# Semaphore clears in the next stage, attention buffers set by head group, and the zero fill moved from the start to a later stage

### Which function is being tuned?

```python
x = x + 0.5 * _L0_ffn_ref(_layernorm(x), ...)   # FP4 quantised gate, up and down
x = x + _L0_attn_ref(_layernorm(x), ...)        # causal softmax, 16 heads of 8, and 8 recurrent steps
x = x + 0.5 * _L0_ffn_ref(_layernorm(x), ...)
x = x + 0.5 * _L1_ffn_ref(_layernorm(x), ...)   # 8 experts, top 2
x = x + _L1_attn_ref(_layernorm(x), ...)        # softmax, not causal
x = x + 0.5 * _L1_ffn_ref(_layernorm(x), ...)
x = x + 0.5 * _L2_ffn_ref(_layernorm(x), ...)   # 8 experts, top 2, and a shared one
x = x + _L2_attn_ref(_layernorm(x), ...)        # linear attention with rotary positions
x = x + 0.5 * _L2_ffn_ref(_layernorm(x), ...)
x = x + 0.5 * _L3_ffn_ref(_layernorm(x), ...)   # ternary weights
x = x + _L3_attn_ref(_layernorm(x), ...)        # linear attention
x = x + 0.5 * _L3_ffn_ref(_layernorm(x), ...)
```

### What does the change do?

Clears: a stage's semaphores are cleared by SyncE at the head of the next stage's block, and the block with the clears and its barrier are gone. Attention core: q_sb and k_sb are set in four parts, one per group of heads, each with its own signal; a first load waits for its own part; the k loads of the very first group are issued by ScalarE. Zero fill: it is issued by SyncE in the first feed-forward stage, after that stage's prefetch.

```diff
--- before.py
+++ after.py
@@ -32,6 +32,9 @@
 NEG = -1.0e30
 
 
+USED = []
+
+
 class Stage:
 
 
@@ -40,9 +43,10 @@
 
     def __init__(self, nc, name, prefetch=None):
         self.nc, self.name, self.stack, self.sems, self.prefetch = nc, name, ExitStack(), [], prefetch
+        self.counters = ExitStack()
 
     def sem(self, name):
-        s = self.stack.enter_context(self.nc.semaphore(f"{self.name}_{name}"))
+        s = self.counters.enter_context(self.nc.semaphore(f"{self.name}_{name}"))
         self.sems.append(s)
         return s
 
@@ -55,15 +59,18 @@
     @contextmanager
     def block(self):
         with self.nc.Block() as block:
+            @block.sync
+            def _(sp):
+                for before in USED:
+                    for s in before.sems:
+                        sp.sem_clear(s)
             yield block
             if self.prefetch:
                 block.sync(self.prefetch)
-        with self.nc.Block() as block:
-            @block.sync
-            def _(sp):
-                for s in self.sems:
-                    sp.sem_clear(s)
         self.stack.close()
+        for before in USED:
+            before.counters.close()
+        USED[:] = [self]
 
 
 class Chain:
@@ -1884,12 +1891,15 @@
         @block.sync
         def _(sp):
             sp.sem_inc(s_mst, 16)
-            sp.wait_ge(s_ones, 1)
-            sp.wait_ge(s_zero, 1)
 
             def load(b, hq):
                 sp.wait_ge(s_second, (b * GROUPS + hq + 1) * 2 * N2)
+                if b == 0:
+                    sp.wait_ge(s_zero, hq + 1)
+                    sp.wait_ge(s_ones, hq + 1)
                 for side, (dst, src) in enumerate(((q_sb, q_parts), (k_sb, k_parts))):
+                    if side and (b, hq) == (0, 0):
+                        continue
                     for r, pair in enumerate(PAIRS):
                         rows = src[pair[side], hq * GH * HD:(hq + 1) * GH * HD, bass.ds(b * SEQ, SEQ)]
                         rows = rows.rearrange("(h y d) t -> y d h t", y=2, d=HD)
@@ -1926,9 +1936,10 @@
 
         @block.gpsimd
         def _(p):
-            p.memset(q_sb[:], 0.0).then_inc(s_zero, 1)
+            for hq in range(GROUPS):
+                p.memset(q_sb[:, hq], 0.0).then_inc(s_zero, 1)
             p.memset(vals[:], 0.0).then_inc(s_zero, 1)
-            p.wait_ge(s_zero, 2)
+            p.wait_ge(s_zero, GROUPS + 1)
 
             def copy(b, hq):
                 p.wait_ge(s_weighed, (b * GROUPS + hq + 1) * N2)
@@ -1998,6 +2009,12 @@
         def _(a):
             a.sem_inc(s_exp, 2)
             a.sem_inc(s_moved, 1)
+            a.wait_ge(s_ones, 1)
+            for r, pair in enumerate(PAIRS):
+                rows = k_parts[pair[1], 0:GH * HD, 0:SEQ].rearrange("(h y d) t -> y d h t", y=2, d=HD)
+                for y in range(2):
+                    at = y * HALF + r * HD
+                    a.dma_start(k_sb[at:at + HD, 0], rows[y]).then_inc(s_loaded[0], 16)
 
             def emit(what, k, b, hq, bank):
                 n = b * GROUPS + hq
@@ -2016,7 +2033,8 @@
         def _(v):
             v.sem_inc(s_read, 2)
             v.sem_inc(s_normed, 1)
-            v.memset(k_sb, 1.0).then_inc(s_ones, 1)
+            for hq in range(GROUPS):
+                v.memset(k_sb[:, hq], 1.0).then_inc(s_ones, 1)
             v.memset(mx[:], -3.0e38).then_inc(s_low, 1)
             v.wait_ge(s_low, 1)
 
@@ -2461,6 +2479,7 @@
         slots = nc.dram_tensor("expert_rows", (SLOT_ROWS, ROW), F32).ap()
         ys = nc.dram_tensor("expert_out", (OUT_ROWS, P), F32).ap()
 
+        USED.clear()
         st = Stage(nc, "start")
         s_set = st.sem("set")
         with st.block() as block:
@@ -2474,8 +2493,6 @@
                 sp.dma_start(g.routes.table[:], d["route"]).then_inc(s_first, 16)
                 sp.wait_ge(s_first, 96)
                 sp.dma_start(g.x[:], d["x"].rearrange("b (n p) d -> p (b n) d", p=P)).then_inc(s_x, 16)
-                sp.wait_ge(s_set, 1)
-                sp.dma_start(slots.rearrange("(p n) w -> p n w", p=P), zero[:].unsqueeze(1).to_broadcast([P, SLOT_ROWS // P, ROW])).then_inc(g.s_clean, 16)
 
             @block.vector
             def _(v):
@@ -2495,7 +2512,10 @@
 
 
         ffn0_weights(nc, g, d, w0_up, w0_down, s_x)
-        ffn0_stage(nc, g, "ffn0_first", w0_up, w0_down, later("a0", pairs0))
+        def clean(sp):
+            loads(sp, "a0", pairs0)
+            sp.dma_start(slots.rearrange("(p n) w -> p n w", p=P), zero[:].unsqueeze(1).to_broadcast([P, SLOT_ROWS // P, ROW])).then_inc(g.s_clean, 16)
+        ffn0_stage(nc, g, "ffn0_first", w0_up, w0_down, clean)
         qkv_stage(nc, g, "qkv0", w_a0, (w_a0["g_attn"], w_a0["b_attn"]), q_parts, k_parts, values, [loaded["a0"]])
         core_stage(nc, g, "core0", True, q_parts, k_parts, m_dram, k_sb, values, att)
         finish0_stage(nc, g, "finish0", att, w_a0)
```

### What did one profiled run look like?

The page is one execution under the profiler, slowest core; times in us unless marked ns, Lnnn a source line. Parts: engine busy times, 40 slices in busy tenths (PEclk is TensorE's granted clock), DMA queues, the critical chain, the costliest instruction groups (busy, mean ns, idle before and its releaser), DMA issues. The chain is left out here.

```text
span 4673.0 us, 64885 instructions
## 1 busy us (share of the span) xinstructions
PE 3380.1 (72%) x19639; PEld 2054.8 (44%) x19639; DVE 2862.6 (61%) x6993; ACT 1833.6 (39%) x2613; POOL 1132.0 (24%) x1286
## 2 busy tenths in 40 slices
PE   0264699986655369579999962966967677897698
PEld 0143133332333258312222232865856566686587
DVE  0485688857668444579999944444555445554553
ACT  0012266653321125327777751531321233453254
POOL 0242100005334454100000016435530454100100
PEclk9976699997777579769999985987977788998799
DMA  9401101100000111210000003121220112000000
GB/s 152 56 0 41 50 27 28 31 2 0 0 18 0 50 50 49 91 36 23 23 17 23 9 30 110 49 75 35 60 62 0 50 55 78 1 0 1 0 0 18
DMA packets 178668, 163.52 MB, mean 35 GB/s; under 512 B 26640, under 2 KB 152144, under 8 KB 177488
## 3 DMA queue, kind: packets, MB, share of 16 engines
q1 hardware_dynamic: 161104, 124.27, 11.6%
q0 software_dynamic: 17280, 35.69, 2.3%
HBM read 88.33 MB, written 70.75 MB: 34 GB/s over the span
## 5 line engine op out<-in xcount | busy, mean ns | idle before, releaser
L2008 ACT ACTIVATE core_pr<-core_two 128x1024 f32<-128x1024 f32 (+3 forms) x896 | 794.5, 933 | 467.8 <-PE core_two L1976 466.9
L2033 DVE TENSOR_REDUCE core_mx<-core_one 128x1 f32<-128x512 f32 x1280 | 800.9, 683 | 28.6 <-PE core_one L1960 25.2
L1960 PE MATMUL core_one<-arena,core_q_sb 64*128 64x512 bf16 (+3 forms) x1792 | 548.7, 381 | 118.8 <-DMA core_q_sb<-core_q_sb 56.5
L1960 PEld LDWEIGHTS core_one<-arena,core_q_sb 64*128 64x128 bf16 x1792 | 140.4, 94 | 703.0 <-DVE core_mx L2033 526.2
L1987 PE MATMUL core_ps_o<-core_pr,core_vals 128*32 128x512 f32 (+3 forms) x3584 | 439.3, 562 | 1.6 <-ACT core_oT L2012 0.5
L1976 PE MATMUL core_two<-core_q_sb,arena 64*128 64x512 bf16 (+3 forms) x1792 | 362.6, 362 | 6.5 <-ACT core_pr L2008 5.5
L1935 POOL COPY core_vals<-arena 128x288 f32<-128x288 f32 x32 | 14.4, 453 | 1142.2 <-PE core_ps_o L1987 1142.1
L2030 DVE CUSTOM_DVE_ANT_0 core_junk<-core_one,behind 128x128 bf16<-128x128 f32 (+3 forms) x512 | 230.4, 486 | 63.8 <-PE core_one L1960 58.4
L370 POOL DMA_INDIRECT expert_out<-arena,moe_first_desti x142 | 143.8, 1013 | 173.1 <-ACT arena L576 142.9
L370 POOL DMA_INDIRECT expert_out<-arena,moe_second_desti x142 | 143.8, 1013 | 172.5 <-ACT arena L576 144.3
L495 PE MATMUL moe_second_bank<-arena 128*128 x1136 | 150.4, 275 | 1.5 <-ACT arena L576 1.5
(11 more groups left out here) (541 smaller groups left out, 7869.1 us busy)
## 6 DMA issues: line engine op xcount, KB each, us to landing
expert_rows<-zero SPq DMA_DIRECT2D x1, 19175.0 KB, 144.9
arena<-expert_rows SPq DMA_DIRECT2D x284, 65.0 KB, 1.8
arena<-expert_out SPq DMA_DIRECT2D x64, 256.0 KB, 4.0
core_q_sb<-q_parts SPq DMA_DIRECT2D x384, 32.0 KB
arena<-k_parts SPq DMA_DIRECT2D x384, 32.0 KB
arena<-in_m_up SPq DMA_DIRECT2D x16, 512.0 KB
q_parts<-qkv_parts SPq DMA_DIRECT2D x16, 384.0 KB, 2.6
k_parts<-qkv_parts SPq DMA_DIRECT2D x16, 384.0 KB, 3.1
```

Of the source, the lines that this page charges most:

```text
L1960: pe.matmul(one[bank][:, 0:width], q_sb[rows, hq, pair, qt * P:(qt + 1) * P], k_sb[rows, hq, pair, kc * CW:kc * CW + width], start=True, s ...
L2008: a.activation(pr[:, k % 2, hp, :, off:CW], two[hp][:, :, off:CW], ACT.Exp, scale=HD ** -0.5).then_inc(s_exp, 1)
L2033: v.tensor_reduce(mx[:, h * TPB + qt, kc:kc + 1], one[bank][:, 0:width], AX.X, ALU.max).then_inc(s_read, 1)
```

### What were the times without the change?

| | |
|---|---|
| median of three runs | 4672.98 us (4669.48 to 4672.99) |
| profiled execution: its time, its span | 4674.81 us, 4673.0 us |
| busy: PE, DVE, ACT, POOL | 72%, 61%, 39%, 24% of the span |
| `expert_rows<-zero`, one transfer of 19175 KB | 144.9 us from issue to landing |
| `x<-in_x`, issued at 5.95 us | 10.1 us from issue to landing |
| DMA share from 13.2 to 153.2 us; from 176 to 330 us | 1.27; 0.03 |
| `L1309`, weight loads; `L2388`, prefetches of the first feed-forward stage | first issues at 13.18 us; at 178.97 us |

### What happened to the run time?

Faster: a run takes 4.2% less time than it did.

The changed kernel takes 4473.24 us (4470.41 to 4475.48, four runs) and the kernel before, in the same rounds, 4671.23 us (4667.41 to 4672.99, four runs). The ratio is 0.9584, with a 95% interval of 0.9568 to 0.96. It is 198 us faster, where 165 were forecast, and lies 12 us under the range.

A forecast was written before the change was run, and what follows sets the result against it. Where the change acts, the prediction took waits on loads, not arithmetic, as the bound. Its terms, 134 (fill) + 18.5 (attention cores) + 12 (stage ends) = 165 us, took 4673 to 4508 us, range 4485 to 4535 us.

The forecast's parts named there:

- the cost of the clears and barriers: Stage ends: 460 clears of 25 ns, 11.5 us, plus a barrier per stage; 0.7 us for 18 boundaries, 12 us.
- a term for the attention core: Start of each attention core: earlier loads and k loads off SyncE's queue save 9.3 us a core, 18.5 us for both.
- The fill: Start stage: weight loads wait behind the zero fill; moving it is worth 134 us, all on the path.
- No cost in its new place: First feed-forward stage, about 150 us: the fill, 144.9 us long, runs beside it and no cost is expected.
- The rival that the fill would starve that stage: First feed-forward and projection stage: starved fetches and stores bring back 144.9 us plus some 25 us, 4678 us; chance of slower 0.02.
- The earlier start by memsets in four parts: Attention core's start: a quarter of the k_sb fill takes 1.72 us, so loads can start 5.2 us sooner.
- k loads from a second queue: Attention core's start: k loads on ScalarE's queue take 4.05 us off SyncE's.

### Why the forecast had the sign and the main term, and was 33 us short

The kernel is 198 us faster mainly because a 19 MB zero fill no longer stands ahead of the first weight loads: 135 us of it. The forecast had that. It was 33 us short because it made the cost of the clears and barriers 18 us too small, and because 22 us more came from stages that no edit touches; a term for the attention core that was 8 us too large hid a part of this.

**The fill.** The forecast's step that the fill in the start stage was what the weights waited for, and that all of that wait lay on the path, holds, and it is the main cause of the outcome. In the two traces VectorE's first work on the weights went from 153.18 to 17.77 us, 135.4 us, where 134 were forecast. With the fill alone moved, the kernel took 4522.8 us beside 4643.5, 121 us by the ratio (114 to 129).

**No cost in its new place.** This held too. Beside the first feed-forward stage the DMA engines are busy for 0.96 of the stage, and it takes 195.6 us instead of 198.0. The rival that the fill would starve that stage did not come about; the stage's own prefetch went out ahead of it, and no wait of the stage was for a transfer behind it. The forecast gave the stage 150 us, about what VectorE is busy in it (150.6); it lasts 198 us, so the fill, 150.9 us long there, had more room than was thought.

**The clears and barriers.** This is the step that failed. The forecast took 460 clears of 25 ns as 11.5 us, and put everything at the stage ends at 12 us. That left next to nothing for 18 barriers: with the few tenths of a microsecond that it gave each, say 0.3, its own figures add up to 17 us. And the 25 ns is the length of one record and not the step from one to the next: at a stage end with 51 clears, first and last start lie 2.7 us apart, and all engines wait there between two barriers. VectorE's gap at that stage end was 3.38 us, 0.69 with the clears moved and the barrier kept, and 0.35 with both gone. So a clear cost 53 ns and a barrier 0.34 us, 24 and 6 us over the kernel. (First to last start of the clears, added up over all stage ends, is 25.4 us.) With this edit alone the kernel took 4614.6 beside 4643.5 us, 32 us by the ratio (25 to 40), and with the barrier kept 4622.8. The term was mis-sized by a factor of two and a half.

**The attention core.** The earlier start by memsets in four parts was right: the first load is issued 1.80 us after the first memset on VectorE begins, where it was 6.91. That k loads from a second queue take 4.05 us off was not. With the core's start alone changed, the idle time before the first matmul fell by 4.9 and 5.4 us in the two cores, 10.3 us and not 18.5, and the kernel took 10 us less by the ratio (2 to 17). With the k loads put back on one queue the changed kernel took 4471.2 us beside 4475.2. From the first load's issue to the first matmul it was 11.3 us, against 13.1 and 11.2 in two traces with two queues. The forecast took the issue time of the loads for their duration. The Trainium skill, page "DMA: Bandwidth & Descriptors", section "Issuing engines are not separate DMA queues", says that transfers run on the same 16 DMA engines whichever engine issues them, so that spreading them saves only the sequencer's time. The traces agree as far as they go: the issues ended 4 us sooner, and the first matmul came no sooner.

**What the sum did not hold.** With the measured sizes it is 135.4 + 30 + 10.3 = 176 us of the 198. No edit accounts for the other 22 us. Some 20 of them are seen in the kernel before itself: its two second-layer expert stages took 334.7 and 334.2 us in the trace that the forecast read, and 326.1 and 322.5 us, 20 us less, in a later trace where only the attention core's start was changed. In those later runs the kernel before took 4643 us and not 4671, and its wait for the weights was 136.35 us and not 146.71. The whole change, run once more beside it, took 4475.2 us: 168 us less. So the gain is 198 us where the kernel before is at its slowest and 168 where it isn't. The forecast of 165 us fits the second by luck: its term for the stage ends is 18 us too small there, and those for the core and the fill are 8 and 9 us too large (134 against 125).

**Why only the kernel before changed with the place** is known for a third of the 28 us. The fill took 144.9 us from issue to landing in the first trace of the kernel before, and 134.6 in the same place later. In the changed kernel it took 150.9 and 127.2 us. So it was slower in the first runs for both kernels, but only the kernel before waits for it.

**What stays open** is why the expert stages were slower in the first trace of the kernel before, and not in that of the changed kernel from the same runs. In the slow expert stage the hand-overs between ScalarE and the matrix engine lag, with no transfer or engine that the profile names:

```profile
3206.09 0.60 ACT L534 ACTIVATE moe_first_hidden<-moe_first_bank 128x512 f32<-128x512 f32 x1 [3.23 <-PE moe_first_bank L113]
3211.07 0.60 ACT L534 ACTIVATE moe_first_hidden<-moe_first_bank 128x512 f32<-128x512 f32 x1 [4.39 <-remote]
```

ScalarE's second step comes 5.0 us after the first. In the later trace the same two steps stand 1.6 us apart:

```profile
3178.80 0.60 ACT L534 ACTIVATE moe_first_hidden<-moe_first_bank 128x512 f32<-128x512 f32 x1 [1.25 <-PE moe_first_bank L113]
3180.38 0.60 ACT L534 ACTIVATE moe_first_hidden<-moe_first_bank 128x512 f32<-128x512 f32 x1 [0.98 <-PE moe_first_bank L113]
```

What made ScalarE wait was not found, and no run was made to find it.

### What carries over to other kernels?

A large transfer ahead of small loads that the next stage waits for cost nearly its whole length here, 135 of 145 us; put behind the loads of a stage that needs no other transfer, it cost nothing. Housekeeping on one engine between two barriers is paid by all engines, and is to be sized by the distance from its first to its last start, not by the length of its instructions. That little time is left after the last issue (1.45 us here) does not show that issuing is the limit: with the issues over 4 us sooner, the first matmul came 7.4 us after the last of them. And where two kernels are compared, the one that waits for a transfer takes on all of that transfer's spread, and the other none of it.

### What did the runs show of the hardware that was not expected?

- Semaphore clears of 25 ns on SyncE follow each other every 53 to 54 ns; a barrier of all engines with nothing in it cost 0.34 us.
- Twelve and twelve loads of 32 KB from two queues took 11.2 to 13.1 us to the first matmul, from one queue 11.3 us, with twice the DMA busy share (0.49 to 0.51 against 0.25) at 79 to 91 against 75 GB/s.
- The same fill, 19175 KB, took 144.9 us in the kernel before and 134.6 us in the same place in the later runs, and the same expert stages 334.7 and 326.1 us. In its new place the fill took 150.9 and 127.2 us. The times of one program in two sets of runs differed by 28 us in 4671, nearly as much as the clears and barriers are worth and more than the core's start.
